# Reads of the gated delta stage: 32x32 tiles on TensorE in place of VectorE products and rates through DRAM

**Profiler page.** How to read it: one execution, slowest core, us unless ns; L and a number is a source line. 1 busy time by engine, 2 the same in 40 slices (tenths; PEclk the granted TensorE clock), 3 DMA queues, 4 the chain that set the end, 5 groups by cost and what they waited for, 6 DMA issues and landing times.

```text
span 445.0 us, 7184 instructions; the slowest of 8 cores (435.1 to 445.0 us)
## 1 busy us (share of the span) xinstructions
PE 356.7 (80%) x2553; PEld 213.6 (48%) x2553; DVE 306.0 (69%) x736; ACT 267.1 (60%) x515; POOL 216.0 (49%) x294
## 2 busy tenths in 40 slices
PE   4889956958967979954988999899997686658586
PEld 1434644536754869721222222455765374634365
DVE  5868997898388887779495754746428866715644
ACT  1387765554555563586999999674454307458451
POOL 9247897998994899204949434200000220327300
PEclk9999998965688575695899999999998879959869
DMA  6111233302533564005300000000000000410000
GB/s 167 41 49 38 59 47 49 130 2 95 142 95 97 144 175 109 1 26 170 92 1 1 1 1 1 1 0 1 0 2 0 1 0 1 126 53 1 3 1 12
DMA packets 18687, 21.56 MB, mean 48 GB/s; under 512 B 2987, under 2 KB 15963, under 8 KB 18524
## 3 DMA queue, kind: packets, MB, share of 16 engines
q1 hardware_dynamic: 16026, 13.59, 11.2%
q10 hardware_dynamic: 2626, 7.52, 6.6%
HBM read 12.14 MB, written 1.18 MB: 30 GB/s over the span
## 4 chain that ended last, share of the span: by engine, by line
PE 40%; DVE 25%; ACT 19%; issue 9%; POOL 3%; DMA 2%; ACTq 1%; POOLq 0%; SPq 0%; DVEq 0%
ACT PX L2358 8%; PE PS L2195 5%; PE PS L2188 4%; PE PS L696 3%; PE PS L2214 3%; PE PS L2176 3%; POOL PX L2065 3%; DVE PS L1261 2%; DVE PRD L1260 2%; ACT QKS L2293 2%; DVE VW L1338 2%; PE PS L2148 2%; PE PS L892 2%; DVE VW L1341 2%; PE PS L1660 2%
## 5 line engine op out<-in xcount | busy, mean ns | idle before, releaser
L2358 ACT ACTIVATE PX<-PS 128x1024 f32<-128x1024 f32 (+3 forms) x112 | 85.3, 936 | 6.5 <-PE PS L2148 6.5
L2065 POOL TENSOR_TENSOR PX<-PX,maskf 128x256 f32<-128x256 f32 (+1 forms) x48 | 43.4, 931 | 28.2 <-ACT PX L2358 28.0
L2176 PE MATMUL PS<-PX,VA 128*32 128x512 f32 (+9 forms) x640 | 53.6, 427 | 4.1 <-POOL PX L2065 4.1
L2148 PE MATMUL PS<-QS,KS 64*128 64x512 bf16 (+9 forms) x320 | 37.7, 307 | 11.3 <-ACT PX L2358 4.4
L2148 PEld LDWEIGHTS PS<-QS,KS 64*128 64x128 bf16 x320 | 12.1, 96 | 53.8 <-ACT PX L2358 32.3
L2533 DVE RECIPROCAL DEN<-DEN 128x512 f32<-128x512 f32 (+1 forms) x12 | 33.8, 2820 | 0.4
L1854 POOL TENSOR_TENSOR TKV<-QKF,VF 128x260 f32<-128x260 f32 x1 | 1.2, 1208 | 66.1 <-DVE QKF L1797 66.1
L2055 POOL TENSOR_TENSOR VA<-QKV,rrms 128x128 f32<-128x128 f32 x16 | 7.7, 516 | 40.3 <-DVE rrms L2463 40.3
L1073 ACT ACTIVATE LQK<-PRD 32x256 f32<-32x256 f32 x32 | 13.3, 416 | 20.1 <-DVE PRD L1323 19.8
L2188 PE MATMUL PS<-HT,fw 128*128 128x512 f32 (+1 forms) x54 | 23.4, 578 | 2.2 <-ACT HT L513 1.8
L2532 DVE LOAD_MASK_SELECT DEN<-PS x12 | 0.2, 14 | 35.1 <-PE PS L2176 34.9
(11 more groups left out here) (377 smaller groups left out, 947.0 us busy)
## 6 DMA issues: line engine op xcount, KB each, us to landing
RB<-rates_d ACTq DMA_DIRECT2D x13, 512.0 KB, 4.5
KS<-QP SPq DMA_DIRECT2D x24, 128.0 KB
RB<-rates_d SPq DMA_DIRECT2D x3, 512.0 KB, 8.0
QS<-QP SPq DMA_DIRECT2D x12, 128.0 KB
LQK<-CY SPq DMA_DIRECT2D x16, 64.0 KB, 2.6
rates_d<-PA SPq DMA_DIRECT2D x1, 1024.0 KB, 3.9
fw<-f_w SPq DMA_DIRECT2D x1, 770.0 KB, 8.2
fmid<-f_mid SPq DMA_DIRECT2D x1, 640.0 KB
```

What stands on the lines that cost most here:

```text
L2065: pool.tensor_tensor(block, block, bcast(L.mask[:], 1, 2 * halves), ALU.mult).then_inc(L.probs_masked, 1)
L2148: last = pe.matmul(PS[:, 2 * (u % DEPTH) + side, at:at + w - c0], KS[rows, pair, kt * P:(kt + 1) * P], QS[rows, pair, qc * w + c0:(qc + 1) ...
L2176: last = pe.matmul(PS[32 * h:32 * h + 32, SCORES_BANKS + it % 2, c0:w], VA[g][:, kt, h, :], px[:, i % 2, at:at + w - c0], start=(kt == 0), ...
L2358: act.activation(tile(PX[u % PDEPTH][:]), tile(PS[:, k:k + 2, :]), ACT.Exp).then_inc(L.probs_ready, 1)
```

**Timings so far.**

| | us |
|---|---|
| median of 3 runs | 446.89 (442.18 to 447.2) |
| the profiled execution, its own time | 447.36 |
| its span, slowest core (others 435.1 to 440.4) | 445.0 |
| TensorE busy / weight loads / VectorE / ScalarE / GpSimd | 356.7 / 213.6 / 306.0 / 267.1 / 216.0 |

**Task.**

```python
def step(carry, x):                       # 1024 tokens, one after another; 16 heads of 8 lanes
    vec, St = carry
    u, r, c, ca, sa, qt, kt, vt, at, bt = x
    ...
    pred = jnp.einsum('bhij,bhi->bhj', St, kt)
    delta = vt - pred
    S_new = at[..., None, None] * St + bt[..., None, None] * (kt[..., :, None] * delta[..., None, :])
    read = jnp.einsum('bhij,bhi->bhj', S_new, qt)
    return ((vec_new, S_new), (vec_new, read))
...
m = _rmsnorm(reads, rms_m_w).reshape(b, s, D)
vread = _rmsnorm(vec_states, rms_v_w)
return (jnp.concatenate([m, vread], axis=-1) @ W_out + b_out) * gate

x = x + attn_a(layernorm(x))              # the stage of the change
x = x + ffn(layernorm(x))
x = x + attn_b(layernorm(x))
x = x + ffn(layernorm(x))
```

**Change tried.** Rates are kept with a column layout that has an identity row, so that one 32-row tile holds the rates of a chunk for 16 tokens and the 8 lanes beside them. TensorE transposes them (8 groups of four 128x128 transposes, in rounds 2 and 3), ScalarE moves them out. Per segment, TensorE applies the states as 32 tiles of 32x32, VectorE adds the values (`values_in`), TensorE applies the rates as 32 tiles (32 rows, 64 columns moving), and VectorE keeps each head's own quarter and sums (`own_heads`). The store of the rates in DRAM, the 64 pieces on VectorE, the staging on ScalarE and the filling matmuls are gone. The first fold of the vector tree goes from GpSimd to VectorE, the square of the vectors from GpSimd to ScalarE, and the output bias from GpSimd to a one-row matmul; the norms of segments 0 to 3 come inside the loop.

```diff
+        RATES_TURNED = {2: range(0, 4), 3: range(4, 8)}
+        READ_OUT = {4: (0, 1), 5: (2, 3), 6: (4,), 7: (5,), 8: (6,)}
+        READ_AT = {(3, 7): 0, (4, 1): 1, (4, 7): 2, (5, 1): 3, (5, 7): 4, (6, 7): 5, (7, 7): 6}
...
-            def reads_of_segment(g):
-                if g in FILLED:
-                    keep_running(pe, MAP_BANK[0], FILLED[g])
...
-                    for i in range(HALF):
-                        last = pe.matmul(to, SB[:, 1 - g % 2, HALF * u + i], QW[:, :, tokens(g * NC + HALF * u + i)],
-                                         start=False, stop=True, skip_group_check=True)
+            def states_applied(g):
+                pe.wait_ge(states_turned, g + 1)
+                if g:
+                    pe.wait_ge(eq_moved, g)
...
+                for u in range(2):
+                    at = eq_columns(g).start + u * ROWS
+                    for i in range(HALF):
+                        n = HALF * u + i
+                        for q in range(P // ROWS):
+                            last = pe.matmul(PS[quarter(i), READ_BANK + q, at:at + ROWS],
+                                             QW[quarter(q), g].rearrange("p w (t c) -> p (w t) c", c=NC)[:, :, n],
+                                             TURNED[g % 2][quarter(q), n * ROWS:(n + 1) * ROWS], start=True, stop=True)
+                last.then_inc(eq_full, 1)
+            def rates_by_token(k, applied):
...
+                for i in range(4):
+                    last = pe.transpose(PS[:, bank, i % 2 * P:(i % 2 + 1) * P],
+                                        PAT[:, 4 * four + i, u * HALF:(u + 1) * HALF].rearrange("p c r -> p (c r)"), ident[:])
+            def reads_of_segment(g, applied):
...
+                for u in range(2):
+                    for j in range(P // ROWS):
+                        heads = g * H + j * (ROWS // HD)
+                        for q in range(HALF):
+                            last = pe.matmul(PS[quarter(j), READ_BANK + q, at:at + C * (ROWS // HD)],
+                                             E[quarter(q), 2 * g + u, quarter(j)],
+                                             RATES[u][quarter(q), :, heads:heads + ROWS // HD], start=True, stop=True)
+                last.then_inc(out_full, 1)
             for g in range(1, SEG + 1):
                 if g < SEG:
                     steps_of_segment(g)
                 if g + 1 < SEG:
                     maps_of_segment(g + 1)
                     sums_of_segment(g + 1)
...
                 if g > 1:
-                    reads_of_segment(g - 2)
+                    states_applied(g - 2)
+                if g == SEG - 1:
+                    norms(0)
+                for k in RATES_TURNED.get(g, ()):
+                    rates_by_token(k, g - 1)
+                for k in READ_OUT.get(g, ()):
+                    reads_of_segment(k, g - 1)
-            def read_piece(k):
...
+            def values_in(g):
...
+                v.wait_ge(eq_full, g + 1)
+                v.tensor_tensor(E[...], PS[:, READ_BANK:READ_BANK + 4, eq_columns(g)], VT[...], ALU.add).then_inc(eq_moved, 1)
+            def own_heads(g):
+                v.wait_ge(out_full, g + 1)
...
+                v.tensor_tensor(to, PS[:, READ_BANK:READ_BANK + 4, out_columns(g)], one_in_four, ALU.mult).then_inc(by_head, 1)
+                v.wait_ge(by_head, g + 1)
+                v.tensor_reduce(RT[:, g * P:(g + 1) * P], to, AX.X, ALU.add).then_inc(reads_made, 1)
...
-            for n in range(READS_FROM + PIECES):
+            for n in range(CHUNKS):
                 g, c = divmod(n, NC)
                 if n < CHUNKS - 1:
                     step(n)
...
-                if k >= 0:
-                    read_piece(k)
+                if FOLD_AT <= n < FOLD_AT + 4:
+                    next(fold_ops)
+                if c == 5 and g:
+                    values_in(g - 1)
+                if (g, c) in READ_AT:
+                    own_heads(READ_AT[g, c])
```

More of the change, by code:

```diff
@@ L281, in hybrid_kernel @@
             KM = sb("KM", [P, 2, 2, HALF, P], at=sa)
-            QW = sb("QW", [P, 2, S], at=sa)
+            QW = sb("QW", [P, SEG, 2, ST], at=sa)
             with ExitStack() as s1:
-                CY = {i: sb(f"CY{i}", [P, S], at=s1) for i in range(2)}
+                CY = {1: sb("CY1", [P, S], at=s1)}
                 PAIR.append(PAIR_AT(2, s1))
-                CY[2] = sb("CY2", [P, S], at=s1)
                 SS = sb("SS", [P, ST], at=s1)
-            RB = sb("RB", [P, 3, HALF, C, C], at=sa)
-            PRA = sb("PRA", [P, 2, HALF, C // 2, C // 2 + 1], at=sa)
-            PRB = sb("PRB", [P, 2, HALF, C // 2, C + 1], at=sa)
+            RATES_FIRST = sb("RATES_FIRST", [P, C, P], at=sa)
+            ROOM = sb("ROOM", [P, 2, SH], at=sa)
             SQR = sb("SQR", [P, SEG // 2, P], at=sa)
@@ L302, in hybrid_kernel @@
             RX = WT[:].rearrange("p u l d -> p (u l d)")[:, 0:SEG // 2 * P].rearrange("p (g x) -> p g x", x=P)
-            TEMP = [RB[:, 2].rearrange("p c t s -> p (c t s)")[:, i * SH:(i + 1) * SH] for i in range(2)]
-            ABOUT = TRT[:].rearrange("p a b s -> p (a b s)")[:, 0:S].rearrange("p (t d) -> p t d", d=D)
+            TEMP = [ROOM[:, i] for i in range(2)]
+            BY_HEAD = ROOM[:].rearrange("p n (u c x) -> p n u c x", u=2, c=HALF)
+            RATES = (RATES_FIRST[:], LA[:].rearrange("p c t s -> p (c t s)").rearrange("p (t l) -> p t l", l=P))
+            E = GAM[:].rearrange("p c t s -> p (c t s)")[:, 0:HALVES_N * P].rearrange("p (n x) -> p n x", x=P)
             KD = LQK[:, 1]
@@ L314, in hybrid_kernel @@
             LANE_MAPS = PRD[:, 0:HD * NC * HD].rearrange("p (i c) -> p i c", i=HD)
-            TURNED = PRD[:, HD * NC * HD:HD * NC * HD + NC * ROWS]
-            SB = LQK[:].rearrange("p w d (c x) -> p w (d c) x", x=P)
-            QD = LQK[:, 0].rearrange("p d (c s) -> p c s d", s=C)
+            TURNED = [PRD[:, HD * NC * HD + i * NC * ROWS:HD * NC * HD + (i + 1) * NC * ROWS] for i in range(2)]
+            QD = LQK[:, 1].rearrange("p d (s c) -> p d s c", c=NC)
             FLAT = PS[:].rearrange("p k c -> p (k c)")
@@ L419, in hybrid_kernel @@
         states_turned = sem("states_turned")
-        states_placed = sem("states_placed")
+        rows_set = sem("rows_set")
+        rates_solved = sem("rates_solved")
+        rates_turned = sem("rates_turned")
+        rates_moved = sem("rates_moved")
         eq_full = sem("eq_full")
         eq_moved = sem("eq_moved")
+        out_full = sem("out_full")
+        by_head = sem("by_head")
         pool_steps = sem("pool_steps")
[L424 to L427, removed]
+        vec_squared = sem("vec_squared")
         reads_made = sem("reads_made")
@@ L585, in hybrid_kernel, with eq_columns, out_columns @@
         GROUP_AT = (0, 0, 3)
-        GROUP_RATE, VEC_RATE = (1, 3, 4), 2
+        GROUP_RATE, VEC_RATE = (1, 2, 4), 3
+        RATE_GROUPS = 2 * C // 4
+        def eq_columns(g):
+            first = CH // 2 + g % 2 * 2 * ROWS
+            return slice(first, first + 2 * ROWS)
+        def out_columns(g):
+            first = g % 2 * HALF * ROWS
+            return slice(first, first + HALF * ROWS)
         def group_slots(j):
@@ L625, in a_sync @@
             for g in range(SEG):
-                sp.dma_start(QW[:, 1, g * ST:(g + 1) * ST], LQK[g * H:(g + 1) * H, 0]).then_inc(qw_loaded, 16)
+                sp.dma_start(QW[:, g, 1], LQK[g * H:(g + 1) * H, 1]).then_inc(qw_loaded, 16)
             w_sync(sp)
             sp.wait_ge(pool_steps, 1)
[L629 to L635, removed]
-            sp.dma_start(VI[PAIRS_N:P, :], VE[0:PAIRS_N, :]).then_inc(first_state, 16)
[L638 to L643, removed]
+            sp.dma_start(VI[PAIRS_N:P, :], VE[0:PAIRS_N, :]).then_inc(first_state, 16)
         def keep_running(pe, bank, times):
@@ new lines, in rates_by_token @@
+            def rates_by_token(k, applied):
+                u, four = divmod(k, C // 4)
+                pe.wait_ge(eq_moved, applied)
+                if k > 1:
+                    pe.wait_ge(rates_moved, k - 1)
+                else:
+                    pe.wait_ge(rows_set, NC)
+                pe.wait_ge(rates_solved, u + 1)
+                for i in range(4):
+                    bank = READ_BANK + 2 * (k % 2) + i // 2
+                    last = pe.transpose(PS[:, bank, i % 2 * P:(i % 2 + 1) * P],
+                                        PAT[:, 4 * four + i, u * HALF:(u + 1) * HALF].rearrange("p c r -> p (c r)"), ident[:])
+                last.then_inc(rates_turned, 1)
@@ new lines, in reads_of_segment @@
+            def reads_of_segment(g, applied):
+                if g:
+                    pe.wait_ge(by_head, g)
+                else:
+                    pe.wait_ge(rates_moved, RATE_GROUPS)
+                pe.wait_ge(eq_moved, applied)
+                for u in range(2):
+                    at = out_columns(g).start + u * C * (ROWS // HD)
+                    for j in range(P // ROWS):
```

(140 more changed lines are left out.)

229 lines of the change are left out of this document (77 added, 152 removed).

**Estimate beforehand.** The loop's round through VectorE and TensorE was taken to bound the kernel, the add's place deciding. Segment 7 some 15 us later (about 7 plus 8), tail some 5 back: net +10 us, likeliest 457 us, range 438 to 470.

**Outcome.** Run time went up by 2.8%.

| | before | after |
|---|---|---|
| median, us | 447.04 | 459.86 |
| lowest run, us | 442.18 | 458.23 |
| ratio after / before | | 1.028, 95% interval 1.024 to 1.033 |
| core 6 of the profiled execution, span, us | 439.0 | 455.3 |
| TensorE / VectorE / ScalarE / GpSimd busy on core 6 | 348.7 / 305.7 / 266.6 / 216.4 | 353.0 / 296.6 / 249.8 / 214.4 |

The kernel is 12.8 us slower (459.86 less 447.04). Core 6 grew by 16.3 us, more than the kernel, as it was not the slowest core before: core 1, on which the earlier trace rows were read, took 445.0 us.

A forecast was written before the change was run, and what follows sets the result against it.

The forecast's parts named there:

- The sum: Loop and tail: segment 7 starts some 15 us later, the tail gets back some 5, net +10 us.
- The place of the add: VectorE's add at step 5 of a segment: TensorE starts the states' tiles only behind three products of that round, 3.9 us.
- The round: One segment's way through VectorE and TensorE: 11.3 us, 12.7 with two own-head pairs, against 9.2 before.
- the 64 small instructions: TensorE's small instructions in a segment's round, priced at 29 ns each, add 1.9 us.
- The low clock: TensorE's part of a round grows by up to 4.5 us at the low clock.
- rounds three and four: State-step loop: these two rounds lose about 7 us of segment 7's some 15 us delay.
- The tail: Behind the loop: some 5 us back, with no products after the last state and last reads needing 1.9 us.
- The rival: 32x32 tiles run side by side under 1 us, TensorE at full clock: 437 us; faster by over 2% got 0.22.

**Why the prediction was right in its sum, and where it failed.**

The kernel was forecast to go from 447 to 457 us and took 459.9. The main cause of the loss is waiting in the loop of state steps, of two kinds: TensorE stands 8.6 us behind GpSimd's solve of the rates, and each round through VectorE and TensorE became serial, with two of the last three at the low clock. With the solve left out the kernel took 452.1 us; with that, TensorE filled, and the values added later, 445.5 us, or 14.3 less. The way from segment 1 to segment 7 grew from 50.7 to 72.8 us on core 6 and from 57.9 to 72.8 on core 1, the slowest before.

**The sum.** It said that segment 7 starts some 15 us later and that the tail gives back 5. On core 1, from whose trace it was worked out, segment 7 came 14.9 us later and the tail gave back 5.3. That is luck in part: up to segment 4 it had 7 us and 4.6 were measured, behind that 8 and 10.3, and in the first part a wait that it did not name stood in for serial rounds that by themselves cost nothing on this core.

**The place of the add.** The forecast said that the add of the values at step 5 would wait for tiles that TensorE starts only behind three other products of the same round, and so make the round serial. The profile shows it: VectorE waits 5.97 us there. With two of these adds moved three steps later, and the sums that follow them two, two rounds took 22.5 us instead of 26.9 and the kernel 3.0 us less.

**The round.** It was priced at 11.3 us, 12.7 with two own-head pairs, plus up to 4.5 at the low clock. With two pairs it took 11.0 at the full clock and 14.1 at the low one, 3.1 more. The term that was mis-sized most is that of the 64 small instructions: 1.9 us were put in, at 29 ns each, from a product with 128 columns moving. They took 0.88 us, 14 ns each, and 0.92 at the low clock. And between the add and the next spread VectorE does five steps, not six, which is 0.5 us.

**The low clock.** It was named only as a surcharge, and the 8 us put in for the last three rounds hardly hold it. From 120 to 158 us the granted clock was 0.63, where the loop before had 0.87. With idle TensorE filled by matmuls that nobody reads, it was 1.00 (2.4 GHz) and the three rounds took 31.9 us instead of 37.9. So about half of the 12.2 us lost there on this core is the clock. The Trainium skill, "TensorE: Matmul & The Clock Gate", section "Loop structure matters more than you think", says that matmuls stay at the high clock when they follow each other without long waits between. This agrees: the 128x512 product that opens a round takes 2.08 us behind a stand of 3.09 us, and 1.12 us in the filled kernel, where the stand is 0.92. The stand just ahead of a product does not decide alone: in the kernel before it took 2.08 us behind one of 1.19, and in the filled kernel 1.12 behind one of 2.13.

**The step that failed: rounds three and four.** The forecast put 7 us there and named no wait for the solved rates. The loss up to segment 4 is 9.9 us on core 6 and 4.6 on core 1, and the wait carries most of it on the one and all of it on the other: with the solve left out this part took 27.9 and 28.2 us, which is 2.9 more than before on core 6 and 2.1 less on core 1, where the kernel before was at the low clock in it. GpSimd's solve took 46.9 us instead of 33.0. Of the 13.9 added, 4.8 went with the fold when that was moved from VectorE back to GpSimd; of the other 9.1 some 6.4 are what twice as many operations of half the size cost in the new layout, by the fastest of each shape, an estimate. Halving and layout weren't told apart. And TensorE takes its work in order, so that transposes which wait for the rates held up the next segment's product, whose input was ready 6 us earlier. In the kernel before, the rates went by DRAM to VectorE's pieces, from step 32 on, and no product of the loop waited for them.

**The tail.** Forecast 5 us back, measured 5.4 on core 6 and 5.3 on core 1.

**The rival.** Tiles under 1 us and a full clock were said to give 437 us. The tiles were that fast, the clock wasn't there; with both, the later adds and no solve to wait for, the kernel took 445.5. The tiles' own speed did not decide.

**What to carry to other kernels.**

Before work is put on an engine in a loop that crosses engines, write down for each wait what stands ahead of it in the other engine's order in the same round; a wait three steps too early cost some 2 us a round here, clock included, at no change in work. Look for work that depends on a slow producer (here transposes of solved rates) ahead of the loop's own product on an engine that works in order: here it held that product up by 6 us. No run here moved the transposes behind it. And count the idle time that taking work away opens: VectorE and ScalarE were relieved by 9 and 17 us, and the kernel lost 13.

**What the runs showed of the hardware.**

Operations of GpSimd that read SBUF were held while VectorE ran a product with two SBUF inputs: 2.07 to 2.09 us instead of 0.67, with their ends 0.5 to 0.6 us behind those of VectorE's. The Trainium skill, "SBUF — State Buffer", section "Who interferes with whom", says that such a VectorE instruction contends with a GpSimd instruction that reads SBUF, and that the later of the two is blocked until the first is done. The traces agree: with the fold away the same operations take 0.67 us.

64 fp32 instructions on 32x32 tiles with 32 columns moving took 0.88 us at the full clock and 0.92 at the low one, so the clock hardly enters; the reads' 64, with 64 columns, took 0.85 and 1.09 from the first start to the last end. That the 128x512 product's time nearly doubles (1.12 to 2.08) while that of the first 64 stays shows that a price from a large product can't be carried over to small tiles.

Filling TensorE did not act alike on all cores: in the profiled run of the filled kernel, cores 3 to 6 had segment 7 by 69 us after segment 1 and cores 0, 1, 2 and 7 by 70 to 72.
